# Scores of a retention layer with half of each product's operands side by side, and one PSUM bank for the queries instead of two

## The diff under test

The high and low part of a head's queries now lie side by side. For the second half of the context, the two matmuls of 128 columns that share the weights `ct_hi` (by `q_hi` and by `q_lo`) become one of 256 columns, which puts its two results into two halves of a PSUM bank; the third (`ct_lo` by `q_hi`) adds to the first half. The scores so take four banks instead of three, and after the last batch VectorE copies one half of the two new banks and adds the other. To make room, the queries have one bank instead of two: both pairs of heads go through it in turn. In the middle steps TensorE makes the first pair, the transposes, the second pair, and then the gate; in the first step the two pairs follow each other, and in the last step the second pair comes behind a gate.

```diff
-        q_hi, q_lo = low.take([H, S]), low.take([H, S])
+        q_pair = low.take([H, 2, S])
+        q_hi, q_lo = (q_pair[:, :, p, :] for p in range(2))
...
-        s_ps = pb("s_ps", [P, 3, DIM])
+        s_ps = pb("s_ps", [P, 4, DIM])
         t_ps = pb("t_ps", [P, 2, DIM])
-        q_ps = pb("q_ps", [P, 2, DIM])
+        q_ps = pb("q_ps", [P, 1, DIM])
+        diagonal = s_ps[:, 2:4, :].rearrange("p b (h r s) -> p (b h) r s", h=2, r=2)
...
             act.wait_ge(s_added, B)
-            for i in range(3):
+            for i in range(2):
                 act.activation(masked[:, i, :], bank(s_ps, i), ACT.Abs).then_inc(s_abs, 1)
+            act.wait_ge(s_summed, 1)
+            act.activation(masked[:, 2, :], masked[:, 2, :], ACT.Abs).then_inc(s_abs, 1)
             gate_out(B - 1, 0)
...
             dve.wait_ge(decay_loaded, 16)
+            dve.wait_ge(s_added, B)
+            dve.tensor_copy(masked_part(2), diagonal[:, :, 0, :]).then_inc(chain, 1)
+            links[0] += 1
+            dve.wait_ge(chain, links[0])
+            dve.tensor_tensor(masked_part(2), masked_part(2), diagonal[:, :, 1, :], ALU.add).then_inc(s_summed, 1)
...
-            for i in range(3):
+            for i in range(4):
                 pe.matmul(bank(s_ps, i), zeros[:, 0:P], zeros[:, :], start=True, stop=False, skip_group_check=True)
...
+            def queries(b, k, i):
+                wait(pe, q_low, 2 * b + i)
+                for h in (2 * i, 2 * i + 1):
+                    out = q_ps[:, 0, (h % 2) * S:(h % 2 + 1) * S]
+                    for n, (g, a) in enumerate(((g_hi, xt_hi), (g_hi, xt_lo), (g_lo, xt_hi))):
+                        mm = pe.matmul(out, g[:, h, :], a[:, k, :, h, :], start=(n == 0), stop=(n == 2))
+                mm.then_inc(q_made, 1)
+
             def step(b, k):
                 pe.wait_ge(xt_high, 2 * b + 2)
                 pe.wait_ge(xt_low, 2 * b + 2)
-                for i in range(2):
-                    wait(pe, q_low, 2 * b + i - 1)
-                    for h in (2 * i, 2 * i + 1):
-                        out = q_ps[:, i, (h % 2) * S:(h % 2 + 1) * S]
-                        for n, (g, a) in enumerate(((g_hi, xt_hi), (g_hi, xt_lo), (g_lo, xt_hi))):
-                            mm = pe.matmul(out, g[:, h, :], a[:, k, :, h, :], start=(n == 0), stop=(n == 2))
-                    mm.then_inc(q_made, 1)
-                if is_between(b, 0, B - 1):
+                at_start, at_end = (isinstance(b, int) and b == n for n in (0, B - 1))
+                queries(b, k, 0)
+                if at_start:
+                    queries(b, k, 1)
+                if not at_end:
                     turn(b + 1, 1 - k)
                 if isinstance(b, int) and b == 0:
                     pe.wait_ge(wg_split, 1)
 
-                if isinstance(b, int) and b == B - 1:
+                if at_end:
                     gate(B - 2, 1 - k, 1)
+                    queries(b, k, 1)
                 else:
+                    if not at_start:
+                        queries(b, k, 1)
                     gate(b, k, 0)
                 pe.wait_ge(q_high, 2 * b + 2)
                 pe.wait_ge(q_low, 2 * b + 2)
                 pe.wait_ge(ct_high, b + 1)
                 pe.wait_ge(ct_low, b + 1)
                 for h in range(H):
-                    for kt in range(2):
-                        out = s_ps[:, h // 2, (h % 2) * S:(h % 2 + 1) * S] if kt == 0 else s_ps[:, 2, h * P:(h + 1) * P]
-                        for c, a in ((ct_hi, q_hi), (ct_hi, q_lo), (ct_lo, q_hi)):
-                            mm = pe.matmul(out, c[:, k, h, kt * P:(kt + 1) * P], a[:, h, kt * P:S], start=False,
-                                           stop=False, skip_group_check=True)
+                    for c, a in ((ct_hi, q_hi), (ct_hi, q_lo), (ct_lo, q_hi)):
+                        pe.matmul(s_ps[:, h // 2, (h % 2) * S:(h % 2 + 1) * S], c[:, k, h, 0:P], a[:, h, :], start=False,
+                                  stop=False, skip_group_check=True)
+                    both = s_ps[:, 2 + h // 2, (h % 2) * S:(h % 2 + 1) * S]
+                    pe.matmul(both, ct_hi[:, k, h, P:S], q_pair[:, h, :, P:S], start=False, stop=False,
+                              skip_group_check=True)
+                    mm = pe.matmul(both[:, 0:P], ct_lo[:, k, h, P:S], q_hi[:, h, P:S], start=False, stop=False,
+                                   skip_group_check=True)
                 mm.then_inc(s_added, 1)
```

More of the change, by code:

```diff
@@ L192, in scores_stage @@
         gate_made, gate_relu, s_added = sem("gate_made"), sem("gate_relu"), sem("s_added")
-        a_ready, a_high, upper_set = sem("a_ready"), sem("a_high"), sem("upper_set")
+        a_ready, a_high, upper_set, s_summed = sem("a_ready"), sem("a_high"), sem("upper_set"), sem("s_summed")
         gates_loaded, wht_loaded, warmed, s_abs = sem("gates_loaded"), sem("wht_loaded"), sem("warmed"), sem("s_abs")
@@ L283, in step @@
                     wait(act, s_added, b)
-                    act.activation(q_hi[:, 2 * i:2 * i + 2, :], bank(q_ps, i).rearrange("p (h s) -> p h s", h=2),
+                    act.activation(q_hi[:, 2 * i:2 * i + 2, :], bank(q_ps, 0).rearrange("p (h s) -> p h s", h=2),
                                    ACT.Copy).then_inc(q_high, 1)
@@ L374, in step @@
                     dve.wait_ge(q_high, 2 * b + i + 1)
-                    dve.tensor_tensor(q_lo[:, 2 * i:2 * i + 2, :], bank(q_ps, i).rearrange("p (h s) -> p h s", h=2),
+                    dve.tensor_tensor(q_lo[:, 2 * i:2 * i + 2, :], bank(q_ps, 0).rearrange("p (h s) -> p h s", h=2),
                                       q_hi[:, 2 * i:2 * i + 2, :].bitcast(F32), ALU.subtract).then_inc(q_low, 1)
```

## What the kernel has to compute

```python
# x: (16, 256, 512), ctx: (16, 256, 512), H = 4 heads of HD = 128
x = x + tanh(g_xattn[0]) * xattn(layernorm(x), ctx, ctx, Wh, wg_w, wo_w, gamma, beta)
x = x + tanh(g_ffn[0]) * moe(layernorm(x), ...)          # 8 experts, top 2, and shared ones

def xattn(x, k, v, ...):
    xh, kh, vh = (t.reshape(b, s, h, hd) for t in (x, k, v))
    Q = einsum('bshd,hde->bshe', xh, Wh);  K = einsum('bshd,hde->bshe', kh, Wh);  V = ...
    scores = einsum('bshe,bthe->bhst', Q, K) / sqrt(hd)
    masked = scores * Dn[None]                           # Dn[h, s, t] is 0 for t > s
    A = maximum(abs(masked.sum(axis=0)), 1.0)            # summed over the batches
    O = einsum('hst,bthe->bshe', A, V).reshape(b, s, dim)
    Y = (O - mean) / sqrt(var + 1e-3) * gamma + beta
    return (relu(x @ wg_w) * Y) @ wo_w
```

## Where the time went without the edit

| what | value |
|---|---|
| device time, median of 3 runs | 1106.53 us (1105.71 to 1109.48) |
| the profiled execution's own time, its span | 1108.12 us, 1106.3 us |
| mean granted TensorE clock of the profiled execution | 0.972 of full speed |
| scores stage in that trace | from the start to about 193 us |
| TensorE busy over the span | 1035.6 us (94%) |
| VectorE, ScalarE, GpSimd busy over the span | 569.3, 480.2, 577.7 us |

### One profiled run, no edit

How to read it: one execution, slowest core, us unless ns; L and a number is a source line. 1 busy time by engine, 2 the same in 40 slices (tenths; PEclk the granted TensorE clock), 3 DMA queues, 4 the chain that set the end, 5 groups by cost and what they waited for, 6 DMA issues and landing times.

```text
span 1106.3 us, 21265 instructions
## 1 busy us (share of the span) xinstructions
PE 1035.6 (94%) x6586; PEld 936.1 (85%) x6586; DVE 569.3 (51%) x1092; ACT 480.2 (43%) x921; POOL 577.7 (52%) x533
## 2 busy tenths in 40 slices
PE   5999998799999998598999999989999999999995
PEld 4899997698899987498999999978888888888884
DVE  6666664367777776367555555433333333333331
ACT  3344345445555554344444444324444444444432
POOL 7989871567666676106776000115555454555542
PEclk7999999799999999799999999999999999999998
DMA  9989882977667664544678998758888988865554
GB/s 356 334 304 319 279 295 87 371 269 279 251 242 264 231 236 179 211 155 151 203 247 305 331 319 309 268 177 202 202 218 207 222 214 211 199 109 102 103 100 58
DMA packets 102671, 252.16 MB, mean 228 GB/s; under 512 B 13088, under 2 KB 21920, under 8 KB 101824
## 3 DMA queue, kind: packets, MB, share of 16 engines
q1 hardware_dynamic: 65760, 160.97, 42.3%
q0 software_dynamic: 24864, 64.46, 24.7%
q10 hardware_dynamic: 11968, 25.69, 6.3%
HBM read 146.34 MB, written 104.73 MB: 227 GB/s over the span
## 4 chain that ended last, share of the span: by engine, by line
PE 59%; POOL 9%; issue 7%; DVE 4%; ACT 2%; DMA 1%; POOLq 0%; SPq 0%; ACTq 0%; DVEq 0%
PE mm_ps L1548 17%; PE mm_ps L1474 13%; PE mm_ps L1563 10%; PE mm_ps L1486 6%; PE y_ps L915 3%; POOL w_out L845 3%; PE x_ps L1501 3%; POOL w_out L847 3%; POOL ring L835 2%; PE h_ps L1522 2%; PE u_ps L870 2%; PE o_ps L885 1%; POOL z L851 1%; DMA xt<-xt_s 0%; PE t_ps L928 0%
## 5 line engine op out<-in xcount | busy, mean ns | idle before, releaser
L1548 PE MATMUL mm_ps<-ring,xt 128*128 x1136 | 196.3, 326 | 3.6 <-issue 2.2
L1474 PEld LDWEIGHTS mm_ps<-xt,ring 128*128 128x128 f32 x1408 | 182.1, 191 | 17.6 <-issue 9.3
L1548 PEld LDWEIGHTS mm_ps<-ring,xt 128*128 128x128 f32 x1136 | 186.2, 189 | 12.2 <-issue 7.5
L1474 PE MATMUL mm_ps<-xt,ring 128*128 128x256 f32 x1408 | 184.4, 283 | 8.8 <-DMA xt<-xt_s 8.3
L1372 DVE SCALAR_TENSOR_TENSOR h<-silu,mm_ps 128x352 f32<-128x352 f32 x71 | 37.0, 521 | 236.0 <-ACT silu L1175 236.0
L1563 PE MATMUL mm_ps<-ring,ht_split 128*128 (+1 forms) x426 | 117.7, 411 | 4.7 <-issue 1.7
L915 PE MATMUL y_ps<-ring 128*128 128x512 f32 x384 | 119.3, 423 | 1.6 <-DVE ring L799 1.6
L1451 POOL DMA_INDIRECT out_dram<-pair,slots x36 | 57.3, 1592 | 86.3 <-ACT pair L1193 55.4
L1563 PEld LDWEIGHTS mm_ps<-ring,ht_split 128*128 128x128 f32 (+1 forms) x426 | 75.9, 188 | 30.4 <-issue 17.3
L1486 PE MATMUL mm_ps<-ring,a_split 128*128 128x512 f32 x352 | 98.0, 396 | 3.6 <-DVE a_split L1337 3.6
L451 PE MATMUL w_ps<-ring 128*128 128x512 f32 x384 | 97.2, 402 | 2.2 <-ACT w_out L260 2.0
(11 more groups left out here) (187 smaller groups left out, 1908.0 us busy)
## 6 DMA issues: line engine op xcount, KB each, us to landing
ring<-expert_s SPq DMA_DIRECT2D x36, 640.0 KB, 5.3
x_in<-x_dram SPq DMA_DIRECT2D x32, 512.0 KB, 5.2
xt_s<-xt_split SPq DMA_DIRECT2D x32, 512.0 KB, 2.6
xt<-xt_s SPq DMA_DIRECT2D x32, 512.0 KB, 5.8
ring<-shared_s SPq DMA_DIRECT2D x4, 2112.0 KB, 10.4
pair<-gu_dram SPq DMA_DIRECT2D x24, 352.0 KB, 4.4
ct_in<-ctx_t_dram SPq DMA_DIRECT2D x16, 512.0 KB, 6.7
c_in<-ctx_dram SPq DMA_DIRECT2D x16, 512.0 KB, 6.0
```

The lines of the kernel that those rows point to most:

```text
L1474: mm = pe.matmul(gu_shared(k, side), ring[:, at:at + P], xt[:, b % 2, :, p, c * P:(c + 1) * P], start=(c == 0 and p == 0), stop=(c == KC - ...
L1548: mm = pe.matmul(gu_routed(k, side), xt[:, k, 0, p, c * P:(c + 1) * P], ring[:, bass.ds(r * EXW + at, INT)], start=(c == 0 and p == 0), st ...
```

## Timing with the edit

The edit cost 1.8% of the run time.

| kernel | median, us | lowest to highest | ratio to before, 95% interval |
|---|---|---|---|
| before | 1106.12 | 1105.56 to 1109.48 (4 runs) | 1 |
| changed | 1129.72 | 1127.23 to 1130.58 (4 runs) | 1.0183 [1.0156, 1.021] |

The change makes the kernel slower by 1.8%. The forecast named the direction and the wait, but 1129.72 us lies just above its range.

What follows compares the result with a forecast made beforehand. TensorE was taken to bound the scores stage: 16 us net lost over 14 middle steps, 1.2 us in the last and at most 0.35 us gained in the first sum to +17 us. Forecast 1123 us, range 1114 to 1128.

Steps and rivals of the forecast that it cites:

- TensorE sets the scores stage: Scores stage: TensorE is busy for all of a 10.55 us middle step, so its gains or waits go straight to the end.
- The products, with four wide matmuls and one narrow per head: Scores products: 2.94 us falls to 2.59, a gain of 0.35 us per step, 5.6 us over 16 steps.
- In the middle steps TensorE waits about 1.5 us ahead of the second pair: Middle steps: TensorE stands still 1.6 and 1.2 us plus handover, 1.5 us; net 1.15 us over 14 steps is 16 us.
- The 0.1 us put down for the handover: Middle steps: about 0.1 us more of TensorE standing still, for the handover after VectorE's first subtraction.
- The subtraction comes late because ScalarE first evicts and stores the gate: Middle steps: VectorE's first subtraction ends only at 130.25 and 140.41 us, as ScalarE first evicts and stores the gate just made.
- strongest way to the other side: Middle steps: ScalarE reaches the first pair at once, transposes cover the exchange, only the 5.6 us gain remains: 1101 us; faster 0.05.
- Step 14 was counted as one of 14 middle steps: Step 14, not treated separately: one of 14 middle steps, each losing 1.15 us net, 16 us together.
- The first step was to gain 0.35 us at most: First step of the scores stage: a gain of 0.35 us at most.
- The last step costs 1.2 us net: Last step: scores wait about 1.5 us for the second pair's eviction and subtraction, 1.2 us net.
- copy and add at the end cost nothing: End of the scores stage: copy and add run on VectorE beside two gates TensorE still makes, and cost nothing.
- the forecast sum of 17 us: Whole kernel: middle steps, last step and first step together make it 17 us slower, 1123 us; slower 0.91.

## Afterwards

### Why the prediction had the cause right and part of the size wrong

The main cause of the slower kernel is the exchange through one query bank. TensorE may not write the second pair of heads before ScalarE has evicted the first pair and VectorE has subtracted it, and only 0.9 us of transposes lie between; in steps 1 to 13 TensorE so waits 1.41 us a step for VectorE's subtraction, where it had no gap before. With the one bank alone put into the kernel before, the scores stage grew by 26.89 us and the kernel took 1133.75 us, 2.2% more than the 1108.00 us of the kernel before in these runs; with the products side by side alone and two banks, the stage shrank by 5.21 us and the kernel took 1104.03 us, 0.5% less. Both together gave 21.43 us in the stage.

The Trainium skill, page "PSUM — Partial Sum Buffer", section "Specifications (TRN2)", gives eight banks per partition. The code after takes 4 for the scores, 2 for the transposes, 1 for the queries and 1 for the gate, so the fourth scores bank could only come from another buffer. The Trainium skill, same page, section "Summary: rules for kernel authors", advises to target a different bank for reading PSUM while a matmul runs. With one query bank the program's semaphores keep the second pair's matmuls and the two reads of the first pair apart in time instead, and in these runs that cost a wait of 1.41 us a step.

Point by point:

- **TensorE sets the scores stage, and what it gains or waits goes to the end.** Right: in 13 middle steps it was busy for all of 137.26 us before; after, 13.79 us were added in the same 13 steps, and the rest of the program stayed the same.
- **The products, with four wide matmuls and one narrow per head, gain 0.35 us a step, 5.6 us in all.** Right in a middle step, where alone they took off 0.36 us; 5.21 us off the stage, as the first step did not gain.
- **In the middle steps TensorE waits about 1.5 us ahead of the second pair, 1.15 net.** Right for steps 1 to 13: the waits were about 1.25 and 1.66 us in turn, 1.41 on average, and the step grew by 1.06 us, 13.79 us in all. The 0.1 us put down for the handover from the subtraction to the next weight load measured 0.05 us (130.08 to 130.13).
- **The subtraction comes late because ScalarE first evicts and stores the gate.** Nearly half right: with the first pair evicted ahead of the gate the wait fell to 0.77 us, not to nothing, and the kernel took 1121.59 us. That rest is the eviction (0.60 us), the subtraction (0.69 us) and three handovers (0.33 us), less the 0.85 us that the transposes take behind the first pair. The prediction's strongest way to the other side, that the transposes cover the whole exchange once ScalarE is free and the kernel takes 1101 us, so does not hold: the exchange is longer than the transposes.
- **Step 14 was counted as one of 14 middle steps, at 1.15 us. This step failed:** it cost 4.02 us. In that step ScalarE's program has 2.5 us of splits for the next stage ahead of the queries' eviction. Before, they had cost TensorE 0.99 us ahead of the scores; with one bank they stood before the second pair, a wait of 3.65 us. The matmuls behind that pause then ran slower, 1.36 us for six query loads instead of 0.77 and 3.63 us for a gate instead of 2.60. With the splits moved behind the evictions, step 14 took 8.94 us instead of 12.78, and the stage was 3.72 us shorter. The wait in the kernel before:

```profile
175.19 2.82 PEld L486 LDWEIGHTS s_ps<-ring 128*128 128x128 f32 x24 [0.99 <-ACT ring L284]
```

- **The first step was to gain 0.35 us at most. This step failed too:** it lost 2.29 us, part of which differs between executions: step 1 began at 33.70 to 34.23 us in the four traces with one query bank, and at 31.94 and 32.18 us in the two traces with two banks. So the one bank and its order cost 1.5 to 2.3 us there. The order puts the second pair directly behind the first, ahead of the transposes, and VectorE, busy until then with the low parts of the gate's weights and of the context, subtracts the first pair only at 21.6 us. The transposes of batch 1 so start at 23.61 us instead of 18.35, and everything that hangs on them follows: evictions, split of the context, moments of the next batch, and behind these on ScalarE the gate's eviction that TensorE waits for. This chain is read from the trace, of which these are the weight loads of the transposes and of the second gate before, then of the second pair, the transposes and the second gate after; no run moved the transposes alone.

```profile
18.35 1.57 PEld L444 LDWEIGHTS t_ps<-ident,xn 128*128 128x128 f32 x8 [4.28 <-DVE xn L340]
29.32 2.59 PEld L451 LDWEIGHTS w_ps<-ring 128*128 128x128 f32 x12 [1.47 <-ACT w_out L260]
```

```profile
22.31 1.35 PEld L473 LDWEIGHTS q_ps<-ring 128*128 128x128 f32 x6 [8.77 <-DVE ring L379]
23.61 1.66 PEld L453 LDWEIGHTS t_ps<-ident,xn 128*128 128x128 f32 x8
31.60 2.59 PEld L460 LDWEIGHTS w_ps<-ring 128*128 128x128 f32 x12 [0.45 <-ACT w_out L262]
```

- **The last step costs 1.2 us net; copy and add at the end cost nothing.** Right: 1.33 us, with a wait of 1.63 us ahead of the scores; the copy and add end at 208.0 us, and two more gates run on TensorE until after that.

Against the forecast sum of 17 us, step 14 is worth +2.9 us, the first step +2.6 (2.29 lost where 0.35 were to be gained), the 13 middle steps -1.2 and the last step +0.1; this makes the 21.4 us of the stage. The step that failed is thus the count: 14 equal steps and a harmless first one, where the rows of the first step and of step 14 in the kernel before would have shown other work ahead of the eviction.

### What to carry to other kernels

A second buffer is worth the length of the exchange that it hides: eviction, subtraction, handovers and whatever the evicting engine's program has ahead of them, less the work that can be put between. Here 0.36 us of matmul time per middle step was bought with a bank that hid 1.41 us. When a buffer is taken away, lay the new order over the trace of the old kernel for every kind of step, first, last and the one in which a helper engine prepares the next stage, since such a step can cost more: here step 14 cost 4.02 us, and a middle step 1.06.

### What the runs showed of the hardware that was not expected

Pauses of 1.1 to 1.7 us in TensorE, in each of 13 steps, left the granted clock at 1.00, the 2.4 GHz level. Behind the one pause of 3.65 us, in step 14, it was lower; the window of that stretch in the changed kernel:

```profile
190.64:195.50 4.86, 4.85 (x17) 4.21 (x18) 2.50 (x4) 2.52 (x4) 0.00 (x0) 0.65 0.00 0
```

A mean of 0.65 lies between the two levels: the clock read 0.51 to 0.50 up to 194.0 us, the lower level of 1.2 GHz, and 1.00 from 195.0 us. With the splits of the next stage moved behind the evictions, and the pause in step 14 so cut to 1.40 us, the same stretch showed:

```profile
190.64:195.50 4.86, 4.86 (x35) 4.54 (x35) 3.71 (x5) 4.38 (x6) 0.00 (x0) 1.00 0.02 4
```

So a wait can cost more than its own length: the six query loads and the gate behind the pause of 3.65 us took 1.6 us more than their 0.77 and 2.60 us elsewhere. The same sum came out with the one bank alone (pause 3.66 us, loads 0.77 us, gate 4.19 us) and with the first pair evicted ahead of the gate (pause 3.41 us, 1.03 and 3.96 us), although the slow stretch began at another load each time.

The granted clock does not tell all. In the first step of the changed kernel six query loads behind a pause of 8.77 us took 1.35 us, while the clock of that stretch (22.31 to 28.50 us) reads 1.00; why the two disagree there stays open.
